# Expert attention over picked (query, expert) pairs in eleven tiles of 128, instead of every query with every expert

## Chip, cores and metric

One Trainium2 chip, all 8 cores. Each core takes one half of one batch row: 256 of its own queries (512 tokens of context for keys and values). No core talks to another. The metric is the device time of the slowest core, in microseconds.

## The reference, cut to what matters

The whole is a cross attention, a mixture of eight attention experts, a second cross attention and a sign-weight network, each added to x. The change is in the mixture:

```python
def _L0_ffn_ref(x, rW1, rb1, ln_g, ln_b, rW2, rb2, qW, qb, kW, kb, vW, vb, oW, ob):
    ...
    probs = jax.nn.softmax(logits, axis=-1)
    tp, ti = jax.lax.top_k(probs, TOP_K)              # TOP_K = 2 of NE = 8
    tp = tp / tp.sum(-1, keepdims=True)
    expert_mask = (jax.nn.one_hot(ti, NE, dtype=probs.dtype) * tp[..., None]).sum(-2)
    gates = jnp.moveaxis(expert_mask, -1, 0)
    def expert_step(acc, params):
        q = (x @ qw.T + qb_).reshape(B, S, H, Dh).transpose(0, 2, 1, 3)   # H = 16, Dh = 16
        k = ...; v = ...                                                  # all 512 tokens
        p = jax.nn.softmax(jnp.einsum('bhqd,bhkd->bhqk', q, k) * scale, axis=-1)
        o = jnp.einsum('bhqk,bhkd->bhqd', p, v)
        o = o.transpose(0, 2, 1, 3).reshape(B, S, E) @ ow.T + ob_
        return (acc + o * g[..., None], None)
```

A query's gate is zero for six of the eight experts, so only 512 of a core's 2048 (query, expert) pairs reach the output.

## The kernel before, in words

`build` runs stages one after the other: `prepare_stage`, `context_attention` (the first attention), `expert_stage`, `second_attention`, `sign_stage`. Each is a block with one program per engine: PE (TensorE), DVE (VectorE), ACT (ScalarE), POOL (GpSimd) and SP, whose queue issues all transfers. The change is in `expert_stage` (L954 to L1590), in `ExpertWeights` (L879) and in the plan (L772 to L858).

The expert stage works expert by expert. For expert m: `project` (L1239) makes q (256 queries) and k (512 tokens) as three float32r products each (high and low parts of weight and x); ACT takes them out of PSUM twice (`project_taken`, L1364), `split_parts` (L1034) on POOL makes three bfloat16 parts, and SP lays the parts out as 96 rows per head (`move_split`, L1071: six transfers for q, six for k). `maxima` (L1184, a = 0 to 15) multiplies one pair of heads for 128 queries with all keys, 2 matmuls of 512 columns into a pair of PSUM banks, and DVE reduces 128x1024 scores to two maxima each (L1422). `split_max` (L1425) on DVE cuts the maxima into three bfloat16 parts, `row_max` (L1229) turns them, ACT copies them (L1392), and `move_max` (L1084) puts them as three more rows under q. `attend` (L1199, a = 0 to 15) multiplies four heads' keys (128 of them) with 256 queries, 4 matmuls of 256 columns, and ACT takes the exponential of 128x1024 (L1337). `values` (L1214) multiplies with the values, in four 32-column tiles of the array side by side. After four k-steps `evacuate` and `move_out` bring numerators and denominators to SBUF; DVE takes the reciprocal (L1443), POOL normalises and adds the bias (L1045), `add` (L1290) multiplies with the output weights as three products and DVE adds gate times result to x (`added_up`, L1454).

So one unit of the stage is a maxima, a values and an attend step, 16 per expert and 128 in all. The order is written out by hand: `PLAN` gives sixteen slots of a round, `AFTER` puts the other steps behind slots, `PLACED` places the router and the first projections, and every engine walks `ALL_STEPS` (L846) and issues only its own kinds, in that order. Units use three pairs of PSUM banks in turn (`SLOTS`); `project`, `project_v`, `row_max`, `add`, `gates`, `bias` share bank 7 (`SH`), each waiting until what was in it before has been taken (`shared`, L1130). The router's twelve small DVE steps lie among the units of experts 0 and 1.

`keep_busy` (L112) issues dummy matmuls while PE would wait.

## Time and profile before

| what | value |
|---|---|
| times of three runs | 434.5, 434.24, 431.58 us; median 434.24 |
| span of the profiled execution, slowest core (core 3) | 432.2 us |
| spans of the eight cores | 426.7 to 432.2 us |
| mean granted TensorE clock, both dies | 0.982 of full speed |

The profiled execution's own time is not listed apart from the three; its span, from the first to the last instruction of core 3, is 432.2 us, and what lies around a span is the difference of some 2 us to the median. A row of the profile names a line, an engine, the operation, output and input, and how often it ran, then busy time and the mean of one. A timeline row begins with start and duration in us; square brackets give the idle time before it and what ended it.

### The profile page before, as it was taken

How to read it: one execution, taken by the hardware profiler on the slowest of the kernel's cores; microseconds unless marked ns; L12 is line 12 of the kernel's file. 1: busy time of each engine (PE TensorE's matmuls, PEld its weight loads, DVE VectorE, ACT ScalarE, POOL GpSimd, SP SyncE). 2: the span in 40 equal slices, each digit the busy share in tenths (PEclk: the TensorE clock that was granted, in tenths of full speed). 3: DMA queues.
4: the chain of work that ended last, by engine and by line, in shares of the span. 5: the costliest groups of instructions: out<-in, count | busy, mean ns of one | idle time of the engine just before them, and what ended most of it. 6: DMA issues, size and time to landing. Idle time of an engine off the chain costs nothing. (4 is left out here: it accounts for less than half of the span.)

```text
span 432.2 us, 8005 instructions; the slowest of 8 cores (426.7 to 432.2 us)
## 1 busy us (share of the span) xinstructions
PE 394.2 (91%) x3130; PEld 250.8 (58%) x3130; DVE 308.2 (71%) x426; ACT 247.1 (57%) x366; POOL 183.3 (42%) x175
## 2 busy tenths in 40 slices
PE   2978895969999999999999999999999989998997
PEld 2627684747444545455455445545534535988897
DVE  3479773595889888869878777877888793564414
ACT  1314641226776776777777678577576586145422
POOL 0059230752723375377458349429222221030235
PEclk9999999597999999999999999999999999999999
DMA  6770008607127226422621711702610400000000
GB/s 146 188 260 16 2 9 216 186 17 216 38 70 198 82 65 163 121 85 87 186 80 36 204 51 55 192 19 83 169 42 14 143 19 26 14 2 2 2 0 26
DMA packets 27247, 38.10 MB, mean 88 GB/s; under 512 B 4337, under 2 KB 16969, under 8 KB 27081
## 3 DMA queue, kind: packets, MB, share of 16 engines
q1 hardware_dynamic: 27209, 37.58, 30.6%
q8 instruction: 25, 0.41, 0.4%
q14 instruction: 13, 0.11, 0.1%
HBM read 13.90 MB, written 0.26 MB: 33 GB/s over the span
## 5 line engine op out<-in xcount | busy, mean ns | idle before, releaser
L1422 DVE TENSOR_REDUCE experts_nmx<-ps 128x2 f32<-128x1024 f32 x128 | 154.0, 1219 | 38.7 <-PE ps L1194 37.7
L1342 ACT ACTIVATE experts_prob<-ps 128x1024 f32<-128x1024 f32 x128 | 131.2, 1026 | 51.3 <-PE ps L1209 50.0
L1224 PE MATMUL ps<-experts_prob,experts_vs 128*32 128x256 f32 x1024 | 81.8, 391 | 1.0 <-ACT experts_out_sb L1402 0.8
L1209 PE MATMUL ps<-experts_qs,experts_ks 99*128 99x256 bf16 x512 | 78.5, 276 | 1.1 <-DVE experts_nmx L1422 1.1
L1194 PE MATMUL ps<-experts_ks,experts_qs 96*128 96x512 bf16 x256 | 79.3, 394 | 0.0
L1209 PEld LDWEIGHTS ps<-experts_qs,experts_ks 99*128 99x128 bf16 x512 | 40.0, 98 | 56.7 <-issue 40.1
L1224 PEld LDWEIGHTS ps<-experts_prob,experts_vs 128*32 128x32 f32 x1024 | 20.2, 107 | 52.5 <-issue 44.5
L117 PE MATMUL ps<-main_const 128*128 128x128 f32 x366 | 49.5, 286 | 1.2 <-PEq L955 0.6
L117 PEld LDWEIGHTS ps<-main_const 128*128 128x128 f32 x366 | 47.0, 201 | 4.2 <-issue 3.1
L1443 DVE RECIPROCAL experts_nd<-experts_nd 128x256 f32<-128x256 f32 x16 | 27.9, 1742 | 2.4 <-DMA experts_nd<-experts_out_sb 2.4
L1040 POOL TENSOR_TENSOR experts_parts_q<-experts_raw_q,experts_parts_q 128x512 bf16<-128x512 f32 x7 | 8.2, 1168 | 45.1 <-ACT experts_raw_q L1376 45.1
L1194 PEld LDWEIGHTS ps<-experts_ks,experts_qs 96*128 96x128 bf16 x256 | 21.3, 101 | 8.9 <-ACT experts_prob L1342 2.9
L1048 POOL TENSOR_TENSOR experts_nd<-experts_nd 128x256 f32<-128x256 f32 x14 | 10.5, 749 | 37.0 <-DVE experts_nd L1443 37.0
L1257 PE MATMUL ps<-expert_weights_xh,expert_weights_w_high 128*128 128x256 f32 (+1 forms) x64 | 18.9, 377 | 6.2 <-ACT experts_raw_q L1376 5.9
L926 POOL TENSOR_TENSOR expert_weights_w_low<-expert_weights_w_raw,expert_weights_w_high 128x1024 fp32r<-128x1024 f32 x8 | 19.8, 2479 | 10.6 <-ACT expert_weights_w_high L920 10.6
L1745 POOL TENSOR_TENSOR sign_hp<-sign_hf,sign_hp 128x256 fp32r<-128x256 f32 x16 | 12.1, 774 | 26.4 <-DVE sign_hp L1735 26.4
L1056 POOL TENSOR_SCALAR experts_nd<-experts_nd,expert_weights_vb 128x256 f32<-128x256 f32 x14 | 13.2, 945 | 22.6 <-PE ps L1307 21.4
L1271 PE MATMUL ps<-expert_weights_wv_high,expert_weights_xh 128*128 128x256 f32 x64 | 20.2, 316 | 0.0
L1040 POOL TENSOR_TENSOR experts_parts_k<-experts_raw_k,experts_parts_k 128x512 bf16<-128x512 f32 x14 | 16.3, 1163 | 7.3 <-ACT experts_raw_k L1379 7.3
L1402 ACT COPY experts_out_sb<-ps 128x256 f32<-128x256 f32 x32 | 11.9, 372 | 12.8 <-PE ps L1224 12.8
L1271 PE MATMUL ps<-expert_weights_wv_low,expert_weights_xh 128*128 128x256 f32 x64 | 18.6, 290 | 0.0
L1271 PE MATMUL ps<-expert_weights_wv_high,expert_weights_xl 128*128 128x256 f32 x64 | 18.5, 289 | 0.0
(248 smaller groups left out, 644.8 us busy)
## 6 DMA issues: line engine op xcount, KB each, us to landing
experts_ks<-experts_parts_k SPq DMA_DIRECT2D x48, 256.0 KB, 4.3
experts_qs<-experts_parts_q SPq DMA_DIRECT2D x48, 128.0 KB, 2.3
expert_weights_w_raw<-in_e_qk SPq DMA_DIRECT2D x8, 512.0 KB, 4.1
experts_nd<-experts_out_sb SPq DMA_DIRECT2D x64, 64.0 KB, 1.9
expert_weights_wv<-in_e_v SPq DMA_DIRECT2D x8, 256.0 KB, 2.8
expert_weights_wo<-in_e_o SPq DMA_DIRECT2D x8, 256.0 KB, 5.1
signs_k<-in_k SPq DMA_DIRECT2D x1, 1024.0 KB, 7.3
expert_weights_w_raw<-in_a SPq DMA_DIRECT2D x2, 512.0 KB, 4.6
```

Source lines behind the costliest of these rows:

```text
L117: nc.tensor.matmul(t.ps[:, bank, 0:P], t.ident, t.ident, start=True, stop=True)
L926: nc.gpsimd.tensor_tensor(self.w_low[m % 2][:], self.w_raw[m % 2][:], self.w_high[m % 2][:].bitcast(F32), ALU.subtract)\
L1040: does.tensor_tensor(mid, raw, high, ALU.subtract)
L1056: biased = does.tensor_scalar(whole, whole, vb[:, m, c:c + 1], None, ALU.add)
L1194: last = nc.tensor.matmul(pair_of("maxima", m, a)[:, j, :], qs[m % QK_DEEP][0:SPLIT_ROWS, 2 * pair + j, q * P:(q + 1) * P], ks[m % QK_DEEP ...
L1209: last = nc.tensor.matmul(pair_of("attend", m, a)[:, j, p * SQ:(p + 1) * SQ], ks[m % QK_DEEP][:, G4 * g + h, k * P:(k + 1) * P], qs[m % QK ...
L1224: last = nc.tensor.matmul(OUT[32 * j:32 * (j + 1), :], vs[m % 2][:, k, G4 * g + j, :, :].rearrange("p d a -> p (d a)"), prob[:, k, j, :], ...
L1257: last = nc.tensor.matmul(out, w[:, col:col + P], x[:, kc, 0:n], start=part == 0 and kc == 0, stop=part == 2 and kc == KC - 1)
L1271: last = nc.tensor.matmul(SH[:, tile * D:(tile + 1) * D], x[:, kc, tok:tok + P], w[:, kc * D:(kc + 1) * D], start=kc == 0 and part == 0, s ...
L1342: nc.scalar.activation(prob[:, k, :, :].rearrange("p (j h) n -> p j (h n)", j=2), pair_of("attend", m, a), ACT.Exp, scale=DH ** -0.5).then ...
L1422: nc.vector.tensor_reduce(nmx[:, q, 2 * pair:2 * pair + 2], pair_of("maxima", m, a), AX.X, ALU.max, negate=True)\
L1443: nc.vector.reciprocal(nd[c][:, 1, :], nd[c][:, 1, :]).then_inc(inverse, 1)
```

## The change

The router runs first. Its mask of two experts per query is summed on PE (`ranks`: a strict triangle of ones times the mask) to give each query a rank within its expert. An expert's first 128 queries form tile m = 0 to 7; at most three experts can have more than 128 of the 256 queries, and their rest forms the tiles 8 to 10 (`picks` finds on DVE which expert each of these has). So there are always M = 11 tiles of 128 slots, whatever the data.

For each tile, `select` makes a one-hot matrix on DVE, `gather` multiplies the normalised queries with it on PE (`t.own`, 4 products), `project_q` multiplies with the expert's q weights (4 float32 products, where q had 12 float32r ones of 256 columns), and at the end `output` (2 products of 256 columns) and `scatter` (2 products with a transposed one-hot, `slot_rows`) bring the result back to the queries. Keys and values stay dense: each of the eight experts projects all 512 tokens as before, both now into a pair of banks. For the extra tiles they must be had again, so `save_k` and `save_v` write every expert's k parts (3 transfers, 768 KB) and values (1 MB) to DRAM on SP's queue, and `gather_k`, `gather_v`, `load_q`, `load_o` fetch those of the picked experts by indirect transfers that POOL issues.

A tile has eight units: `maxima` two heads with 512 keys as before, `attend` eight heads of 128 queries (8 matmuls of 128 columns, 8 weight loads), `values` eight heads of 128 queries. A round has eight slots, and attend runs one slot ahead of its round, values one behind. What is float32 at the output is no longer split in high and low parts. The first two tiles' projections, the router and the first gather stand in a list `START` ahead of all units; the dummy matmuls beside the first projections are gone. In `second_attention` and `sign_stage` nothing changes.

```diff
+TOP, T = 2, P
+EXTRA = (SQ * TOP - E) // T
+M = E + EXTRA
...
+def round_plan(n):
+    plan = {s: [("maxima", n + 1, s)] for s in range(STEPS)}
+    for s in range(STEPS):
+        for kind, at in ("values", s - 1), ("attend", s + 1):
+            tile, a = n + at // STEPS, at % STEPS
+            plan[s].append((kind, tile, a))
+            if kind == "values" and a % TK == TK - 1:
+                plan[s] += [("evacuate", tile, a // TK), ("move_out", tile, a // TK)]
+    plan[0] += [("row_max", n, 1), ("max_taken", n, 1), ("move_max", n, 1), ("project", n + 2, 0), ("project_taken", n + 2, 0),
+                ("split_k", n + 2, 0), ("select", n + 2)]
+    plan[1] += [("project", n + 2, 1), ("project_taken", n + 2, 1), ("split_k", n + 2, 1), ("gather", n + 2), ("gathered", n + 2), ("gather_v", n + 1)]
+    plan[2] += [("project_q", n + 2), ("q_taken", n + 2), ("split_q", n + 2), ("norm", n - 1, 1), ("gather_k", n + 2)]
+    plan[3] += [("project_v", n + 1, 0), ("max_split", n + 1, 0), ("move_k", n + 2)]
+    plan[4] += [("project_v", n + 1, 1), ("values_taken", n + 1), ("row_max", n + 1, 0), ("max_taken", n + 1, 0),
+                ("move_max", n + 1, 0), ("output", n - 1), ("output_taken", n - 1), ("move_q", n + 2), ("save_v", n + 1)]
+    plan[5] += [("split_w", n + 3), ("scatter", n - 1), ("added_up", n - 1), ("save_k", n + 2)]
+    plan[6] += [("load_kv", n + 5), ("load_q", n + 4), ("load_o", n + 1)]
+    plan[7] += [("max_split", n + 1, 1), ("norm", n, 0)]
+    return [step for s in range(STEPS) for step in plan[s]]
...
+STATIC = ("project", "project_taken", "split_k", "move_k", "save_k", "project_v", "values_taken", "save_v", "split_w", "load_kv")
+LATE = ("gather_k", "gather_v")
+def exists(kind, m):
+    return 0 <= m < (E if kind in STATIC else M) and (kind not in LATE or m >= E)
+ROUTE_STEPS = 10
+PICK_STEPS = 7
+CHOICE = 2 * ROUTE_STEPS
+START = [("load_kv", 2), ("load_kv", 3), ("route_hidden", 0), ("project", 0, 0), ("project_taken", 0, 0), ("split_k", 0, 0), ("route_norm", 0),
+         ("route_turn", 0), ("project", 0, 1), ("project_taken", 0, 1), ("split_k", 0, 1), ("route_logits", 0),
+         ("route", 0, 0), ("route", 0, 1),
+         ("project_v", 0, 0), ("project_v", 0, 1), ("values_taken", 0), ("save_v", 0)]
+START += [("route", 0, i) for i in range(2, ROUTE_STEPS)]
+START += [("split_w", 2), ("move_k", 0), ("project", 1, 0), ("project_taken", 1, 0), ("split_k", 1, 0),
+          ("project", 1, 1), ("project_taken", 1, 1), ("split_k", 1, 1),
+          ("ranks", 0), ("select", 0), ("gather", 0), ("gathered", 0), ("project_q", 0), ("q_taken", 0), ("split_q", 0), ("move_q", 0), ("load_q", 2),
+          ("project_v", 1, 0), ("project_v", 1, 1), ("values_taken", 1), ("save_k", 0), ("split_w", 3),
+          ("gates_made", 0), ("move_k", 1), ("save_v", 1), ("save_k", 1)]
+BEHIND = {
+    ("maxima", 0, 5): [("gates", 0), ("gates_kept", 0)],
+    ("maxima", 0, 7): [("bias", 0), ("bias_added", 0)],
+    ("maxima", E, 1): [("load_w1", 0)],
+    ("values", M - 1, STEPS - 1): [("evacuate", M - 1, 1), ("move_out", M - 1, 1), ("context", 0)],
 }
...
+for i in range(PICK_STEPS):
+    BEHIND.setdefault(("attend", 0, 1 + i), []).append(("picks", 0, i))
+for j in range((M + 1) // 2):
+    BEHIND.setdefault(("attend", max(2 * j, 1), 3), []).append(("slots", j))
...
+def all_steps():
+    steps, placed = list(START), set(START) | {step for steps in BEHIND.values() for step in steps}
+    for n in range(-1, M + 1):
+        for step in round_plan(n):
+            if step not in placed and exists(*step[:2]):
+                steps.append(step)
+                steps += BEHIND.get(step, [])
...
+HOLDS = {"maxima": 3, "attend": 3, "project": 5, "project_v": 5}
+SLOT_LIST = [s for s in ALL_STEPS if s[0] in ("maxima", "attend") or (s[0] in ("project", "project_v") and s[2] == 0)]
...
+def pair_slots():
+    until, user, slots, before = [0] * 3, [None] * 3, {}, {}
+    for i, step in enumerate(SLOT_LIST):
+        pair = min(range(3), key=lambda p: (until[p], p))
+        slots[step], before[step] = pair, user[pair]
+        until[pair], user[pair] = max(i, until[pair]) + HOLDS[step[0]], step
+    return slots, before
+SLOTS, SLOT_BEFORE = pair_slots()
+QK_DEEP, V_DEEP, ROWS_DEEP = 3, 2, 4
...
+        V_WIDTH = 2 * TK * D
+        k_kept = nc.dram_tensor("k_kept", (E * DH * KEPT, HE * S), BF16, kind="Internal").ap()
+        v_kept = nc.dram_tensor("v_kept", (E * P, V_WIDTH), F32, kind="Internal").ap()
...
+            def move_k(r, m):
+                if m >= QK_DEEP:
+                    r.wait(scores, step_count(m - QK_DEEP, STEPS - 1))
+                    r.wait(k_saved, k_saved_count(m - QK_DEEP))
+                r.wait(k_raw, two_count(m, 1))
+                move_parts(r, ks[m % QK_DEEP], parts_k, K_PARTS, (k_low, two_count(m, 1)), k_moved)
...
+            def save_k(r, m):
+                r.wait(k_moved, moved_count(m))
+                r.wait(k_saved, k_saved_count(m - 1))
+                kept = k_kept[m * DH * KEPT:(m + 1) * DH * KEPT, :]
+                for g in range(KEPT):
+                    sp.dma_start(kept[g::KEPT, :], ks[m % QK_DEEP][g:SPLIT_ROWS:len(K_PARTS), :, :].rearrange("r h n -> r (h n)"))\
+                        .then_inc(k_saved, 16)
+            def save_v(r, m):
+                r.wait(v_taken, m + 1)
+                r.wait(v_saved, v_saved_count(m - 1))
+                sp.dma_start(v_kept[m * P:(m + 1) * P, :], values[m % V_DEEP][:]).then_inc(v_saved, 16)
+            def move_out(r, m, c):
...
+            def gather(r, m):
+                shared(r, "gather", m)
+                pe.wait_ge(selected, m + 1)
+                for c in range(KC):
+                    for k in range(TQ):
+                        last = nc.tensor.matmul(SH[:, c * T:(c + 1) * T], t.own[:, k, c * P:(c + 1) * P], sel[:, k, :],
+                                                start=k == 0, stop=k == TQ - 1)
+                last.then_inc(misc_made, 1)
+            def project_q(r, m):
+                shared(r, "project_q", m)
+                pe.wait_ge(xs_taken, m + 1)
+                pe.wait_ge(*wq_loaded(m))
+                for c in range(KC):
+                    for kc in range(KC):
+                        col = (c * KC + kc) * P
+                        last = nc.tensor.matmul(SH[:, c * T:(c + 1) * T], wq[m % 2][:, col:col + P], xs[:, kc, :],
+                                                start=kc == 0, stop=kc == KC - 1)
+                last.then_inc(misc_made, 1)
...
+                if c == 0:
+                    pair_free(r, "project", m, 0)
+                    r.wait(weights.w_split, m + 1)
+                out = pair_of("project", m, 0)[:, c, :]
+                products = [(w_high[m % 2], xh), (w_high[m % 2], xl), (w_low[m % 2], xh)]
...
+                for part, (w, x) in enumerate(products):
+                    for kc in range(KC):
+                        col = (c * KC + kc) * P
+                        last = nc.tensor.matmul(out, w[:, col:col + P], x[:, kc, :], start=part == 0 and kc == 0,
+                                                stop=part == 2 and kc == KC - 1)
+                last.then_inc(k_made, 1)
...
+                for h in range(HC):
+                    j, p = divmod(h, HC // 2)
+                    last = nc.tensor.matmul(pair_of("attend", m, a)[:, j, p * T:(p + 1) * T],
+                                            ks[m % QK_DEEP][:, HC * c + h, k * P:(k + 1) * P],
+                                            qs[m % QK_DEEP][:, HC * c + h, :], start=True, stop=True)
...
+            def output(r, m):
+                shared(r, "output", m)
+                pe.wait_ge(*wo_loaded(m))
+                for c in range(KC):
+                    pe.wait_ge(normed, two_count(m, c))
+                    last = nc.tensor.matmul(SH[:, 0:D], nd[m % 2][c][:, 0, :], wo[m % 2][:, c * D:(c + 1) * D],
+                                            start=c == 0, stop=c == KC - 1)
                 last.then_inc(misc_made, 1)
...
+            def scatter(r, m):
+                if m == M - 1:
+                    keep_busy(nc, t, 5, 2)
+                shared(r, "scatter", m)
+                pe.wait_ge(y_taken, m + 1)
+                pe.wait_ge(slots_made, m // 2 + 1)
+                for k in range(TQ):
+                    last = nc.tensor.matmul(SH[:, k * D:(k + 1) * D], slot_rows[:, m % ROWS_DEEP, k * P:(k + 1) * P], ys[:],
+                                            start=True, stop=True)
+                last.then_inc(misc_made, 1)
...
+            def q_taken(r, m):
+                r.wait(misc_made, misc_count("project_q", m))
+                if m:
+                    r.wait(q_low, m)
+                if m == E:
+                    act.wait_ge(extra_picked, 1)
+                r.wait(q_moved, moved_count(m - 1))
+                for out in (parts_q[:, 0], raw_q):
+                    for c in range(KC):
+                        last = nc.scalar.activation(out[:, c, :], SH[:, c * T:(c + 1) * T], ACT.Identity, bias=qb[:, c, m:m + 1])
+                last.then_inc(q_raw, 1)
...
+            def values_taken(r, m):
+                r.wait(v_made, 2 * (m + 1))
+                if m >= V_DEEP:
+                    r.wait(summed, step_count(m - V_DEEP, STEPS - 1))
+                    r.wait(v_saved, v_saved_count(m - V_DEEP))
+                if m < V_DEEP:
+                    r.wait(v_ones, m + 1)
+                nc.scalar.copy(values[m % V_DEEP][:].rearrange("p (c n a) -> p c n a", c=2, a=2)[:, :, :, 0],
+                               pair_of("project_v", m, 0)).then_inc(v_taken, 1)
...
+            def gather_k(r, m):
+                r.wait(k_saved, k_saved_count(E - 1))
+                r.wait(k_fetched, fetched_count(m - 1))
+                r.wait(scores, step_count(m - QK_DEEP, STEPS - 1))
+                fetch(ks[m % QK_DEEP][0:SPLIT_ROWS, :, :].rearrange("r h n -> r (h n)"), k_kept, k_row[0:SPLIT_ROWS, m - E:m - E + 1], k_fetched)
...
```

## Rows read from the trace of the kernel before

**Rows 1.** The page, part 1: the slowest core and busy time per engine.
```profile
span 432.2 us, 8005 instructions; the slowest of 8 cores (426.7 to 432.2 us)
PE 394.2 (91%) x3130; PEld 250.8 (58%) x3130; DVE 308.2 (71%) x426; ACT 247.1 (57%) x366; POOL 183.3 (42%) x175
```

**Rows 2.** The line of attend: duration ns min/median/max, first and last start.
```profile
L1209 PE MATMUL ps<-experts_qs,experts_ks x512: 270/273/421, 102.1 to 363.0; 99*128 99x256 bf16 x171
```

**Rows 3.** Windows, one round of sixteen units (busy us per engine, PEclk, DMA share, GB/s).
```profile
200.47:235.33 34.86, 34.05 (x296) 18.26 (x288) 27.72 (x29) 25.42 (x35) 20.58 (x21) 1.00 0.40 115
```

**Rows 4.** Timeline of PE, a unit without other work (start, duration).
```profile
116.13 0.60 PE L1194 MATMUL ps<-experts_ks,experts_qs 96*128 96x512 bf16 x2
116.66 0.64 PE L1224 MATMUL ps<-experts_prob,experts_vs 128*32 128x256 f32 x8
117.23 0.61 PE L1209 MATMUL ps<-experts_qs,experts_ks 99*128 99x256 bf16 x4
117.68 0.60 PE L1194 MATMUL ps<-experts_ks,experts_qs 96*128 96x512 bf16 x2
```

**Rows 5.** Groups by line, of a unit and of what stands beside it.
```profile
L1422 DVE TENSOR_REDUCE experts_nmx<-ps 128x2 f32<-128x1024 f32 x128 | 154.0, 1219 | 38.7 <-PE ps L1194 37.7
L1342 ACT ACTIVATE experts_prob<-ps 128x1024 f32<-128x1024 f32 x128 | 131.2, 1026 | 51.3 <-PE ps L1209 50.0
L1443 DVE RECIPROCAL experts_nd<-experts_nd 128x256 f32<-128x256 f32 x16 | 27.9, 1742 | 2.4 <-DMA experts_nd<-experts_out_sb 2.4
L1432 DVE CAST experts_nms<-experts_nmx 128x16 bf16<-128x16 f32 x16 | 5.9, 371 | 0.5
L1433 DVE TENSOR_TENSOR experts_nm_rest<-experts_nmx,experts_nms 128x16 f32<-128x16 f32 x16 | 13.1, 819 | 0.5
L1434 DVE CAST experts_nms<-experts_nm_rest 128x16 bf16<-128x16 f32 x16 | 7.5, 469 | 0.6
L1435 DVE TENSOR_TENSOR experts_nms<-experts_nm_rest,experts_nms 128x16 bf16<-128x16 f32 x16 | 8.2, 515 | 0.6
L1379 ACT ACTIVATE experts_parts_k<-ps,expert_weights_qkb 128x512 bf16<-128x512 f32 x16 | 11.0, 688 | 12.5 <-PE ps L1257 11.4 <-DMA experts_ks<-experts_parts_k 1.1
L1040 POOL TENSOR_TENSOR experts_parts_k<-experts_raw_k,experts_parts_k 128x512 bf16<-128x512 f32 x14 | 16.3, 1163 | 7.3 <-ACT experts_raw_k L1379 7.3
```

**Rows 6.** Timeline of PE, two projections, the context keys and the last output.
```profile
88.27 0.63 PE L1257 MATMUL ps<-expert_weights_xl,expert_weights_w_high 128*128 128x512 f32 x2
88.74 0.62 PE L1257 MATMUL ps<-expert_weights_xh,expert_weights_w_low 128*128 128x512 f32 x2
...
201.59 0.28 PE L1271 MATMUL ps<-expert_weights_wv_high,expert_weights_xl 128*128 128x256 f32 x1
201.71 0.28 PE L1271 MATMUL ps<-expert_weights_wv_low,expert_weights_xh 128*128 128x256 f32 x1
...
366.10 1.10 PE L1281 MATMUL ps<-main_ctxnT,expert_weights_w_raw 128*128 128x64 f32 x8
372.87 1.89 PE L1307 MATMUL ps<-expert_weights_wo,experts_nd 128*128 128x256 f32 x8
```

**Rows 7.** Weight loads of attend (bf16) and of the context keys (f32).
```profile
L1209 PEld LDWEIGHTS ps<-experts_qs,experts_ks x512: 95/98/152, 101.7 to 362.9; 99*128 99x128 bf16 x171
...
L1281 PEld LDWEIGHTS ps<-main_ctxnT,expert_weights_w_raw x8: 186/192/192, 366.1 to 366.9; 128*128 128x128 f32 x8
```

**Rows 8.** The start of the stage: timeline, and the line of maxima.
```profile
70.45 3.88 SPq L1082 DMA_DIRECT2D experts_ks<-experts_parts_k  x6
74.53 0.84 ACT L1376 ACTIVATE experts_parts_q<-ps,expert_weights_qkb 128x256 bf16<-128x256 f32 x2 [9.96 <-DMA experts_qs<-experts_parts_q]
...
L1194 PE MATMUL ps<-experts_ks,experts_qs x256: 377/381/650, 81.3 to 347.2; 96*128 96x512 bf16 x128
```

**Rows 9.** Transfers: the queue, and issues by tile (KB each, us to landing).
```profile
q1 hardware_dynamic: 27209, 37.58, 30.6%
experts_ks<-experts_parts_k SPq DMA_DIRECT2D x48, 256.0 KB, 4.3
```

More of the change, by code:

```diff
@@ L44 @@
 MAX_ROWS = SPLIT_ROWS + NPARTS
+KEPT = 3
+K_SOURCE = [K_PARTS.index(part) for part in K_PARTS]
 def bcast(ap, axis, n):
@@ L78 @@
 NCONST = sum(w for _, w in CONST_WIDTHS)
+AWAY = 512.0
+SLOT_WIDTHS = (("lower", 2 * P), ("count", T), ("before", E * E), ("expert", E), ("extra", EXTRA), ("row", 1), ("key_row", 1),
+               ("slot", 1), ("late_slot", 1))
+SLOT_CONST = {name: slice(sum(w for _, w in SLOT_WIDTHS[:i]), sum(w for _, w in SLOT_WIDTHS[:i + 1]))
+              for i, (name, _) in enumerate(SLOT_WIDTHS)}
+NSLOT_CONST = sum(w for _, w in SLOT_WIDTHS)
 class Scope:
@@ L793 @@
-LEAD = 5
-LAG = 2
-PLAN = []
-for slot in range(STEPS):
-    PLAN += [("maxima", 1, slot)]
-    for kind, ahead in ("values", LEAD - LAG), ("attend", LEAD):
-        later, at = divmod(slot + ahead, STEPS)
-        PLAN += [(kind, later, at)]
-        if kind == "values" and at % TK == TK - 1:
-            PLAN += [("evacuate", later, at // TK), ("move_out", later, at // TK)]
-    PLAN += AFTER.get(slot, [])
-ROUTE_STEPS, ROUTE_FROM = 12, STEPS - 4
-THIRD = ("maxima", 0, 12), ("maxima", 0, 14), ("maxima", 1, 0)
@@ L829 @@
 for k in range(EARLY_SIGNS):
-    PLACED["attend", E - 1, LEAD + k] = [("signs", E - 1, k)]
-OWN_PLACE = [step for steps in PLACED.values() for step in steps]
-def round_steps(n):
-    steps = []
-    for kind, ahead, *arg in PLAN:
-        step = (kind, n + ahead, *arg)
-        if 0 <= n + ahead < E and step not in OWN_PLACE:
-            steps += PLACED.get(step, []) + [step]
-    return steps
-ROUNDS = range(-3, E + 2)
-ALL_STEPS = [s for n in ROUNDS for s in round_steps(n)]
-MISC = ("row_max", "project", "add", "project_v", "gates", "bias")
@@ L849 @@
[L849 to L858 removed]
+    BEHIND.setdefault(("maxima", M - 1, k), []).append(("signs", 0, k))
+def all_steps():
[5 more added lines that the diff above has]
+                steps += BEHIND.get(step, [])
+    return steps
@@ new lines @@
+ALL_STEPS = all_steps()
+assert len(set(ALL_STEPS)) == len(ALL_STEPS)
+MISC = ("row_max", "gather", "project_q", "slots", "output", "scatter", "gates", "bias")
+MISC_LIST = [s for s in ALL_STEPS if s[0] in MISC]
+MISC_AT = {step: i for i, step in enumerate(MISC_LIST)}
+HOLDS = {"maxima": 3, "attend": 3, "project": 5, "project_v": 5}
[7 more added lines that the diff above has]
+    return slots, before
@@ L876 @@
 QW = 4 * KC * P
+KW = KC * KC * P
 class ExpertWeights:
@@ L1037, in split_parts, with value_columns @@
+        pair_freed = {"maxima": lambda m, a: (maxed, step_count(m, a)), "attend": lambda m, a: (exped, step_count(m, a)),
+                      "project": lambda m, a: (k_raw, two_count(m, 1)), "project_v": lambda m, a: (v_taken, m + 1)}
+        def value_columns(m, k, h):
+            start = 2 * (k * D + h * DH)
+            return values[m % V_DEEP][:, start:start + 2 * DH]
+        def split_parts(r, does, steps, raw, parts, low_sem):
             high, mid, low = (parts[:, i] for i in range(NPARTS))
-            r.wait(raw_ready, project_count(m, a))
@@ new lines, in project_v @@
+            def project_v(r, m, half):
+                if half == 0:
+                    pair_free(r, "project_v", m, 0)
+                    r.wait(weights.w_split, m + 1)
+                out = pair_of("project_v", m, 0)[:, half, :]
+                products = [(xh, w_high[m % 2]), (xl, w_high[m % 2]), (xh, w_low[m % 2])]
+                for tile in range(2):
+                    tok = (2 * half + tile) * P
+                    for kc in range(KC):
+                        for part, (x, w) in enumerate(products):
+                            last = nc.tensor.matmul(out[:, tile * D:(tile + 1) * D], x[:, kc, tok:tok + P],
+                                                    w[:, KW + kc * D:KW + (kc + 1) * D],
+                                                    start=kc == 0 and part == 0, stop=kc == KC - 1 and part == 2)
+                last.then_inc(v_made, 1)
@@ L1230, in row_max @@
                 shared(r, "row_max", m, c)
[L1231 removed]
+                r.wait(max_split, two_count(m, c))
                 if m == 0 and c == 0:
                     pe.wait_ge(ident_set, 1)
[L1234 to L1237 removed]
@@ L1262, in project_v @@
[L1262 to L1274 removed]
+                nc.tensor.matmul(SH[0:NPARTS * HC, 0:T], nms[:].rearrange("p a h -> p (a h)"), ident[:],
+                                 start=True, stop=True).then_inc(misc_made, 1)
@@ L1559, in _ @@
             nc.vector.tensor_copy(ident[:], t.ident).then_inc(ident_set, 1)
-            Rounds(dve, {"maxima": maxima, "max_split": split_max, "split_qk": split_qk, "norm": norm, "added_up": added_up,
-                         "signs": signs_made, "context": context,
+            dve.wait_ge(weights.small_in, weights.small_count)
+            step(nc.vector.tensor_copy(lower[:], slot_const("lower")))
+            Rounds(dve, {"maxima": maxima, "max_split": split_max, "select": select, "gathered": gathered, "slots": slots,
+                         "norm": norm, "added_up": added_up, "signs": signs_made, "context": context,
```

750 lines of the change are left out of this document (354 added, 396 removed).

## The prediction

> **What bounds the kernel now.** First the page's part 1: PE is busy for 394.2 of 432.2 us, DVE for 308.2, ACT for 247.1 [rows 1]. Then where the expert stage's units lie: attend runs from 102.1 to 363.0 us, so 261 us, 60% of the span, are sixteen-unit rounds [rows 2]. One round, from one transfer of the maxima to the same one an expert later, is 34.86 us: PE 34.05, DVE 27.72, ACT 25.42, POOL 20.58, DMA share 0.40 [rows 3]. PE sets the end there. The timeline shows what a unit costs on PE from start to start: maxima 0.53, values 0.57, attend 0.45, together 1.55 us [rows 4]. Sixteen make 24.8; the other 10 of the round are projections, output and small products. In a unit DVE needs 1.22 us and ACT 1.03 [rows 5], so both follow PE. In the chain of waits' place I use the groups by line, since an engine that never idles has no chain to follow.
>
> **The units.** Before 128, after 11 x 8 = 88, each with the same 128x1024 scores for DVE and ACT. Maxima is the same pair of matmuls, 0.53. Values has the same columns in total, half as long and twice as many, with 32-column weights: 0.57 again. Attend has the same 1024 columns but eight weight loads, not four. That can't be quicker than 0.45, as the columns remain. The other end: the context keys' eight float32 matmuls stream only 64 columns each, and the eight take 1.10 us with a tail of 0.28 for the last, so 0.117 each; with so few columns it is the load that paces them [rows 6]. Eight of these would be 0.94. But a bfloat16 load lasts 98 ns where that float32 load lasts 192 [rows 7]; by that ratio it is 0.060 each, 0.48 per attend. I take 0.48, since it is the same kind of load, and a unit of 1.58. The Trainium skill speaks against this ("TensorE: Matmul & The Clock Gate", section "Back-to-back issue gap"): in its words a stream of load and matmul pairs with N=128 sustains about 81 ns per matmul. By it attend would be 0.65, a unit 1.75. No row here has bfloat16 loads before 128 columns, so neither is shown.
>
> **A static round** (tile n attends, tile n + 1 has its maxima, k of tile n + 2 and v of n + 1 are projected). Eight units 12.6. K: 12 matmuls of 512 columns, a pair each 0.47: 2.8. V: 24 of 256 at 0.12: 2.8 [rows 6]. Gather and q projection: 8 float32 instructions each (a float32 product is two), 0.117: 1.9. Output and scatter: 4 of 256 columns each; the eight of the last output took 1.89, some 0.21 each: 1.7 [rows 6]. Two row_max and the slots' products, an estimate from their columns at the pace above: 0.4. PE's sum is 22.2.
>
> To this come PE's waits, which I get by walking the eight slots in the written order.
> (a) In slot 0 row_max of the second half waits for DVE's last reduction and max_split: 1.22 plus four small instructions whose means add up to 2.17 [rows 5], 3.4 us, beside which PE has three steps of 1.58 and the next maxima of 0.53, less what ran before. 0.8; and since DVE then still has a reciprocal (half of 1.74) and the reduction of that maxima, while the projection holds one of the three bank pairs, the next maxima waits 0.5.
> (b) In slot 4 `output` waits for bank 7, until ACT has copied the row_max. In the list `values_taken` (1024 elements, like an exponential 1.03) stands before this copy, and project_v just before row_max. So 1.5 us in which PE has nothing.
> (c) The next round's first maxima needs move_q, which SP issues after move_max: six issues at 3.88/6 = 0.65 [rows 8] and a landing of 2 to 4 us. By the walk it lands within 0.5 us of being needed: 0 here, a rival below.
> A static round is 22.2 + 2.8 = 25.0. DVE in it: 8 x 1.22 + 2 x 2.17 + 2 x 0.87 + some 2 of select, gathered, slots and added_up = 17.9, hidden. ACT some 16, POOL 14, hidden.
>
> **All rounds.** Round 0 has no output and scatter (-1.7) but the picks, some twenty DVE instructions of which a part shows (+0.7): 24. Rounds 1 to 5: 125. Round 6 without a k projection: 22.2. Rounds 7 to 9 without either: PE 16.6, but DVE's 17.9 and the same waits of (a) and (b) in fewer steps: 20 each, 60; here the indirect transfers have a whole round to land. Round 10: seven units of attend and values that ACT paces, 1.2 each: 8.5. Sum 240, against 261 now.
>
> **The start.** This is dearer. Before, the first maxima start at 81.3 [rows 8]. After, no query can be used until the router, the ranks, the gather and a q projection are through, and the list puts tile 1's keys before tile 0's queries on ACT and POOL. Walk: the blocks change at 59 as before; the router's first half and tile 0's projections take ACT to 70.7, POOL's split (three of 1.16 per chunk [rows 5]) to 74.4. SP issues save_v of 1 MB at 73.7, then six k moves of 256 KB: 2.6 MB. At the pace of the whole queue, 37.58 MB in 30.6% of the span, 284 GB/s [rows 9], that is 9.2 us: landed at 83, in line with the 4.3 from issue to landing [rows 9]. Already before, an ACT copy of the next q waits 9.96 us, until 74.53, for such moves to land [rows 8]. Only then may ACT write tile 1's keys: four copies at 0.6 (0.69 each, overlapped [rows 5]), 85.4. POOL then has 7.0 us for their splits, 91.2, and 1.8 to 2.2 for tile 0's q, 93.4. Three last q moves and their landing: 98. The ranks chain on DVE (some 25 instructions of 0.2 us) ends before 83 and is hidden by this. From 98, eight reductions of 1.22, one max_split and two gathers make 14 us; beside it SP waits for tile 1's k before save_k and issues move_max and then move_q of tile 1 behind it, and 1.8 MB more of saves lie ahead in the queue. Round 0 starts at about 115. Before, attend's first round starts at 102.1 [rows 2]. So the start costs 13.
>
> **The end of the stage.** The last reciprocal is half (-0.9), the output one product for two (-0.9), then an ACT copy (+0.5), two scatter products (+1.1) and a normalisation on POOL in place of DVE (+0.2): 0. The rest of the kernel is as before.
>
> **Sum.** Last attend at 115 + 240 = 355, now 363: 8 us less. The profiled span 432.2 becomes 424; the median shown lies 2.0 above that span, so 426 us. Own range of this case 414 to 438.
>
> **Rivals.**
> A, slower: attend is paced by its eight weight loads. For it: one row in which the load and not the columns set the pace. Against it: bfloat16 loads last half as long. The price is at most 0.46 x 88 = 40, so 466 at worst; the kernel is no faster than before from 8/88 = 0.09 us more per attend, 71 ns per matmul. At half of the price 446. By the page's 81 ns: 0.17 x 88 = 15, 441.
> B, same or slower: SP's queue and its transfers set the round. Saves, gathers and smaller q moves take 38.1 MB to some 61 MB; a static round moves 5 MB in 25 us, 200 GB/s, 70% of the 284 above, where now it is 0.40 [rows 3]. SP has 25 issues at 0.65, 16 us, and waits in between. Then (c) is not 0: from row_max in slot 4 over move_max, move_q and its landing to the next maxima, 1.5 to 2 us more in each of ten rounds: 443.
> C, faster: the waits (a) and (b) are mostly filled, as PE runs ahead, and the start is 5 us shorter: 6 x 22.7 + 21 + 3 x 18.6 + 8.5 = 222, and 426 - 18 - 5 = 403.
> That the change does less work than it says isn't a rival: the counts 88 and 11 are constants of the program.
>
> **How the numbers follow.** Forecast 0.42, C 0.20, A 0.20, B 0.18. Some 1% (4.3 us) is what a measurement of this kernel tells from no change. Faster: 0.32 of the forecast's 0.42, all of C, 0.01 of B: 0.53. Within 1%: 0.06 of the forecast, 0.04 of A, 0.04 of B: 0.14. Slower: the rest, 0.33. Range 403 to 456: from C to somewhat above A's half price; beyond it less than 2 in 10.
>
> **What would show it.** Right: 88 reductions and 88 exponentials of unchanged length; attend at 0.48 from start to start of its neighbours; a round of some 25 us with two PE gaps, before row_max (released by DVE) and before output (released by ACT's copy of the maxima); first maxima near 98 and first attend near 112. Wrong: attend above 0.57 (A); PE's idle before maxima released by a transfer of qs in every round, DMA share above 0.7 (B); rounds under 23.5 (C). Wrong altogether: an extra tile that waits for its gathered keys or values.

## The result and the profile after

The kernel after takes 463.44 us (median of five runs, 460.4 to 480.3), the kernel before 434.5 beside it; the ratio is 1.066, 95% interval 1.060 to 1.072. It is 6.6% slower, where 426 was forecast and 456 was the upper end of the range. The profiled execution took 460.4 us, with a span of 458.6 on core 3. In some executions of any kernel the cores of one die are slower; all ratios, and the times in the table of experiments, leave these executions out, and of e8_again one was left, so it has a time and no ratio.

The page of after, part 1, against [rows 1]:

```profile
span 458.6 us, 9119 instructions; the slowest of 8 cores (447.0 to 458.6 us)
PE 369.9 (81%) x3675; PEld 270.6 (59%) x3675; DVE 257.5 (56%) x471; ACT 198.3 (43%) x323; POOL 164.9 (36%) x178
```

PE has 24 us less to do, DVE 51, ACT 49, and the span is 26 longer. Busy time has become waiting, and some of the busy time left runs at a lower clock. The lines of maxima and attend show where it begins and ends, against [rows 2] and [rows 8]:

```profile
L1278 PE MATMUL ps<-experts_ks,experts_qs x176: 377/381/650, 97.2 to 377.8; 96*128 96x512 bf16 x176
L1292 PE MATMUL ps<-experts_qs,experts_ks x704: 216/219/314, 115.2 to 389.6; 99*128 99x128 bf16 x176
```

First maxima at 97.2, forecast 98. The last attend is at 389.6, forecast 355. Behind it come 69.0 us, where before it was 69.2: the end of the stage costs nothing, as forecast. So the whole miss lies between 97 and 390. I cut that at the second row_max of each round (line 1318), which stands in slot 0; rounds 0, 3, 4, and 6 to 8, in the columns of [rows 3]:

```profile
119.09:143.41 24.32, 20.94 (x240) 12.97 (x238) 19.84 (x42) 12.85 (x20) 9.91 (x11) 0.87 0.51 145
195.92:221.24 25.32, 23.10 (x272) 16.12 (x270) 14.64 (x24) 15.16 (x23) 13.18 (x14) 1.00 0.75 204
221.24:247.58 26.34, 23.42 (x276) 16.41 (x275) 16.95 (x26) 15.28 (x23) 14.84 (x16) 1.00 0.57 170
272.18:301.52 29.34, 21.89 (x265) 14.80 (x263) 16.59 (x27) 11.81 (x18) 6.83 (x12) 0.93 0.62 173
301.52:329.69 28.17, 21.06 (x236) 13.14 (x235) 15.23 (x23) 10.58 (x17) 7.05 (x11) 0.80 0.61 164
329.69:358.64 28.95, 19.63 (x239) 12.14 (x238) 16.19 (x23) 10.70 (x17) 7.05 (x11) 0.85 0.49 124
```

| stretch | forecast | measured |
|---|---|---|
| to the start of round 0 (forecast), to its cut (measured) | 115 | 119.1 |
| rounds 0 to 5 | 149 | 153.1 |
| round 6, 7, 8 | 22.2, 20, 20 | 29.3, 28.2, 29.0 |
| from there to the last attend | 28.5 | 31.0 |

The cut lies 1.0 us inside a round: round 0 starts at 118.1, with the first maxima of tile 1. So the start is 3 us over the forecast, and the last stretch 3.5. 24 of the 35 us are in rounds 6 to 8, and these have the least work of the rows shown. What PE waits for in all, by what ended the wait (us in total, times, longest):

```profile
PE ps L1278 <- DMA experts_qs<-experts_parts_q: 33.9, 8, 12.4
...
PE ps L1326 <- ACT experts_nm L1439: 7.8, 8, 1.1
PE ps L1292 <- DMA experts_qs<-experts_nm: 4.8, 4, 3.7
PE ps L1236 <- DVE experts_slot_rows L1499: 4.2, 5, 0.8
```

Of the 33.9, 12.4 are the start. The timeline of PE has the large ones of the rest:

```profile
296.18 0.62 PE L1292 MATMUL ps<-experts_qs,experts_ks 99*128 99x128 bf16 x8 [3.70 <-DMA experts_qs<-experts_nm]
298.57 1.03 PE L1278 MATMUL ps<-experts_ks,experts_qs 96*128 96x512 bf16 x2 [1.77 <-DMA experts_qs<-experts_parts_q]
...
326.74 1.03 PE L1278 MATMUL ps<-experts_ks,experts_qs 96*128 96x512 bf16 x2 [6.01 <-DMA experts_qs<-experts_parts_q]
...
355.70 1.03 PE L1278 MATMUL ps<-experts_ks,experts_qs 96*128 96x512 bf16 x2 [7.38 <-DMA experts_qs<-experts_parts_q]
```

The first line is an attend that waits for a move of the maxima; the three others are the first maxima of tiles 8, 9 and 10, the extra tiles. The row names the parts of q as the releaser. But the instruction waits for two things, its q and its keys. POOL's timeline shows when the keys of tile 9 are issued:

```profile
310.86 0.67 POOL L1058 TENSOR_TENSOR experts_parts_q<-experts_raw_q,experts_parts_q 128x256 bf16<-128x256 f32 x1 [8.40 <-ACT experts_raw_q L1421]
...
314.21 1.00 POOL L1702 DMA_INDIRECT experts_ks<-k_kept,experts_k_row  x1 [0.17 <-issue]
```

They are issued 12.7 us into a round that was to be 20 long, as POOL comes to them behind the split of q in slot 2, not because anything they need is missing (0.17 us idle). 96 rows of 16 KB are 1.57 MB. From 316 to 322 all transfers together move 241 GB/s at a share of 1.02. The list of issues has the median time to landing of all three key fetches. For the issues in 314.2 to 314.8 alone it has the one of tile 9, and for those in 318.8 to 319.35 the last of tile 9's six q parts (64 KB, issued at 318.81):

```profile
experts_ks<-k_kept,experts_k_row POOLq DMA_INDIRECT x3, 11.7
...
experts_ks<-k_kept,experts_k_row POOLq DMA_INDIRECT x1, 10.2
...
experts_qs<-experts_parts_q SPq DMA_DIRECT2D x1, 64.0 KB, 7.9
```

Time of issue and time to landing together: the keys land at 324.4, the last q part at 326.7, and PE starts at 326.74. So the profile names the releaser rightly. But a q part otherwise takes 2.0 us (median of all 66), and here the six take 7.9 to 10.5. The queues in 318 to 322, packets and MB, show what holds them:

```profile
q0 software_dynamic: 59, 0.97, 105.1%
q1 hardware_dynamic: 11, 0.01, 0.7%
```

q0 carries the indirect fetches and q1 what SP issues. The q parts stand behind the bytes of the keys. It is the same for tile 8 (keys at 295.8, last q part at 298.5) and tile 10 (353.4 and 355.7). Of the waits of 1.77, 6.01 and 7.38 us the keys' own landing explains 0, 3.7 and 5.1; the rest are the q parts that land behind them.

The size of a unit came out as shown here, to be read against [rows 4]:

```profile
217.82 0.60 PE L1278 MATMUL ps<-experts_ks,experts_qs 96*128 96x512 bf16 x2
218.35 0.64 PE L1308 MATMUL ps<-experts_prob,experts_values 128*32 128x128 f32 x16
218.93 0.62 PE L1292 MATMUL ps<-experts_qs,experts_ks 99*128 99x128 bf16 x8
```

Maxima 0.53, values 0.58, and attend 0.45 (from 192.25 to the maxima at 192.70, likewise 193.81 to 194.26): eight weight loads cost what four did.

### The profile page after: what moved, and what is told of

It reads as the page before. It is cut to its first block and busy times, and to the rows that moved or that the text cites. A ratio compares the mean times of both kernels' runs of the same rounds, so it can differ in the third digit from the quotient of the medians.

```text
span 458.6 us, 9119 instructions; the slowest of 8 cores (447.0 to 458.6 us)
## 1 busy us (share of the span) xinstructions
PE 369.9 (81%) x3675; PEld 270.6 (59%) x3675; DVE 257.5 (56%) x471; ACT 198.3 (43%) x323; POOL 164.9 (36%) x178
## 5 line engine op out<-in xcount | busy, mean ns | idle before, releaser
L1468 DVE TENSOR_REDUCE experts_nmx<-ps 128x2 f32<-128x1024 f32 x88 | 106.2, 1216 | 86.1 <-PE ps L1278 85.8
L1389 ACT ACTIVATE experts_prob<-ps 128x1024 f32<-128x1024 f32 x88 | 90.3, 1026 | 78.4 <-PE ps L1292 78.4
L1278 PE MATMUL ps<-experts_ks,experts_qs 96*128 96x512 bf16 x176 | 59.6, 425 | 34.5 <-DMA experts_qs<-experts_parts_q 33.9
L1292 PE MATMUL ps<-experts_qs,experts_ks 99*128 99x128 bf16 x704 | 57.5, 227 | 5.8 <-DMA experts_qs<-experts_nm 4.8
L1308 PE MATMUL ps<-experts_prob,experts_values 128*32 128x128 f32 x1408 | 60.4, 293 | 0.8 <-ACT experts_prob L1389 0.6
L1308 PEld LDWEIGHTS ps<-experts_prob,experts_values 128*32 128x32 f32 x1408 | 35.2, 114 | 40.9 <-issue 32.0
L1058 POOL TENSOR_TENSOR experts_parts_k<-experts_raw_k,experts_parts_k 128x512 bf16<-128x512 f32 x16 | 18.5, 1158 | 39.7 <-ACT experts_raw_k L1408 39.7
L1504 DVE RECIPROCAL experts_nd<-experts_nd 128x128 f32<-128x128 f32 x22 | 20.9, 948 | 12.7 <-DMA experts_nd<-experts_out_sb 12.7
L1326 PE MATMUL ps<-expert_weights_wo,experts_nd 128*128 128x256 f32 x44 | 13.2, 426 | 8.5 <-ACT experts_nm L1439 7.8
L1264 PE MATMUL ps<-expert_weights_w_high,expert_weights_xh 128*128 128x256 f32 x64 | 19.7, 308 | 0.0
L1061 POOL TENSOR_TENSOR experts_parts_k<-experts_raw_k,experts_parts_k 128x512 bf16<-128x512 f32 x16 | 18.5, 1159 | 1.3
```

Of the source, the lines that this page charges most:

```text
L1058: does.tensor_tensor(mid, raw, high, ALU.subtract)
L1061: does.tensor_tensor(low, raw, mid, ALU.subtract).then_inc(low_sem, 1)
L1264: last = nc.tensor.matmul(out[:, tile * D:(tile + 1) * D], x[:, kc, tok:tok + P], w[:, KW + kc * D:KW + (kc + 1) * D], start=kc == 0 and p ...
L1278: last = nc.tensor.matmul(pair_of("maxima", m, a)[:, j, :], qs[m % QK_DEEP][0:SPLIT_ROWS, 2 * a + j, :], ks[m % QK_DEEP][0:SPLIT_ROWS, 2 * ...
L1292: last = nc.tensor.matmul(pair_of("attend", m, a)[:, j, p * T:(p + 1) * T], ks[m % QK_DEEP][:, HC * c + h, k * P:(k + 1) * P], qs[m % QK_D ...
L1308: last = nc.tensor.matmul(OUT[32 * j:32 * (j + 1), u * T:(u + 1) * T], value_columns(m, k, HC * c + HC // 2 * u + j), prob[:, k, HC // 2 * ...
```

## The experiments

Theory: the keys' fetch for the extra tiles, issued late on POOL and long in the queue, sets rounds 6 to 8, by its own landing and by what it holds up. Rivals: the volume of all transfers wherever they are issued; the rounds' own chain with nothing to fill it; the moves of the q parts by themselves. All edits are on the kernel after. Ratios are to the kernel before, run beside each (some 433 us); 0.01 is 4.3 us. The times are medians.

| run | ratio | 95% interval | us |
|---|---|---|---|
| after | 1.066 | 1.060 to 1.072 | 463.4 |
| e1_keys_early | 1.049 | 1.042 to 1.055 | 451.9 |
| e2_queries_first | 1.044 | 1.040 to 1.049 | 451.5 |
| e3_maxima_copied_first | 1.056 | 1.051 to 1.062 | 457.8 |
| e4_busy | 1.064 | 1.059 to 1.070 | 459.9 |
| e12_busy_fewer | 1.055 | 1.051 to 1.059 | 457.2 |
| e5_no_fetch | 0.999 | 0.996 to 1.001 | 432.3 |
| e13_no_key_fetch | 1.000 | 0.997 to 1.003 | 433.7 |
| e6_no_saves | 0.987 | 0.982 to 0.992 | 426.7 |
| e7_w1_late | 1.023 | 1.015 to 1.030 | 444.5 |
| e8_together | 0.988 | 0.983 to 0.993 | 427.7 |
| e8_again | | | 427.7 |
| e9_keys_slot6 | 1.002 | 0.992 to 1.011 | 433.4 |
| e10_values_slot5 | 0.991 | 0.985 to 0.998 | 428.9 |
| e11_together_no_fetch | 0.954 | 0.950 to 0.958 | 413.6 |

**e1_keys_early.** POOL's order changes, that of every other engine stays.

```diff
-    plan[0] += [("row_max", n, 1), ...
+    plan[0] += [("gather_k", n + 2), ("row_max", n, 1), ...
-    plan[2] += [..., ("norm", n - 1, 1), ("gather_k", n + 2)]
+    plan[2] += [..., ("norm", n - 1, 1)]
```

> Only POOL's order changes: the indirect fetch of tile n+2's keys stands at the front of round n, not behind the split of q and a normalisation in slot 2. Theory (late issue): the three waits of 5.5, 6.0 and 7.4 us ahead of the first maxima of tiles 8 to 10 are the landing of these keys, 12 to 15 us after an issue that POOL reaches only in mid-round; issued 8 to 14 us earlier they land in time, the clock stays at its upper level, and the rounds 6 to 8 fall from 29.3, 28.2 and 29.0 us to about 23, 21 and 21: 463.4 becomes about 441. Rival (transfers set it): 1.5 MB of keys beside the other traffic take the whole round wherever they start, and the move of the maxima lands late behind them: 455 or more. Second rival (it is the q parts, as the profile names them as the releaser): no change, 463.

0.017 less, 7.5 us (11.5 by the medians), a third to a half of what was expected. Nothing of q was touched, and yet the last q part of tile 8 lands 1.9 us after its issue, where it took 8.1: alone the q parts were not late, but behind the fetch. Round 6 is at 22.9 as hoped, with a wait of 0.2 us ahead of tile 8's maxima. Rounds 7 and 8 are at 24.7 and 28.1 (core 1):

```profile
295.97:320.63 24.66, 18.54 (x237) 11.62 (x235) 16.61 (x26) 10.57 (x17) 9.21 (x14) 0.89 0.78 209
320.63:348.69 28.06, 21.93 (x240) 13.91 (x239) 13.06 (x21) 10.63 (x17) 4.94 (x7) 0.79 0.49 128
```

Attend now waits 2.88 at 314.8 for a move of the maxima, 6 KB, that SP had issued at 305.7: the rival of volume has its share, as a small move behind large ones. Tile 9's first maxima still waits 2.15 us for q parts, issued to landed 7.9 us, with its keys there 7.7 us before.

**e5_no_fetch, e13_no_key_fetch, e6_no_saves.** What the fetches and the saves cost in all. The steps are left out of the list, and the waits for them with them (LATE is `gather_k` and `gather_v`); the extra tiles then compute with stale keys or values. The diff is e5_no_fetch, e13_no_key_fetch has `gather_k` alone in LEFT_OUT, e6_no_saves also `save_k` and `save_v`:

```diff
+LEFT_OUT = LATE
...
-        keys_in = lambda m: (k_moved, moved_count(m)) if m < E else (k_fetched, fetched_count(m))
+        keys_in = lambda m: (k_moved, moved_count(min(m, E - 1)))
```

> Left out: the indirect fetches of keys and values for tiles 8 to 10, which use whatever lies in their buffers; the work of PE, DVE and ACT is the same. Theory: what rounds 6 to 8 take beyond PE's 20 to 22 us is the fetch, as a late landing and as traffic ahead of the small moves; rounds 6, 7 and 8 take 23, 21 and 21 us and the total is 441. Rival: it is these rounds' own chain (maxima, copy, move, reductions) that is long with no projections to fill it, and half the clock with it; then it is no quicker than the kernel with early keys, 453.

> Left out: the indirect fetch of the keys for tiles 8 to 10 alone, which use what lies in their buffers; the values are fetched. If the keys are what is waited for (1.5 of 2.5 MB, and issued late), most of the 29 us goes with them: 435. If the volume of both is the cause, 0.4 of it stays: 445.

> Left out: the fetches as in the run before, and save_k and save_v, 14 MB written to DRAM. Theory: the saves cost some 2 us at the start (1 MB ahead of tile 0's keys) and 0.3 a round: 4 us less than without the fetches alone, 437. Rival (SP's queue and the saves set the static rounds): 1.5 to 2 us a round, 12 us or more less, 429.

Without the fetches 0.067 less, 29 us, more than the 22 expected, and without the keys' alone 28.5: the values cost nothing that the intervals show while the keys do not stand beside them. The windows of e13_no_key_fetch, rounds 6 to 8:

```profile
271.50:294.37 22.87, 20.63 (x265) 14.27 (x263) 15.64 (x26) 11.94 (x19) 5.12 (x8) 1.00 0.41 126
294.37:312.40 18.03, 16.94 (x237) 11.03 (x235) 14.62 (x23) 10.55 (x17) 6.14 (x9) 1.00 0.64 199
312.40:332.43 20.03, 17.72 (x241) 11.37 (x239) 16.05 (x26) 10.67 (x17) 6.19 (x10) 1.00 0.31 100
```

22.9, 18.0, 20.0 against a forecast of 22.2, 20, 20: the work in these rounds was sized well, and their own chain isn't the cause. Nor are the q parts by themselves. Their moves, issued from 284 to 330, in after and in this run:

```profile
experts_qs<-experts_parts_q SPq DMA_DIRECT2D x12, 64.0 KB, 8.4
...
experts_qs<-experts_parts_q SPq DMA_DIRECT2D x18, 64.0 KB, 2.2
```

The saves, 14 MB, cost 0.012 more, 5 us. Where, the profiles do not show: the first maxima start at 94.3 without them, and at 96.2 to 102.3 in the profiles that keep them and have the same start. Rounds 2 to 4 are 25.2, 23.9 and 25.4; with the saves they are 25.2, 27.2 and 25.8 in e5_no_fetch, but 25.2, 23.8 and 26.0 in e1_keys_early. So the saves do not add 1.5 to 2 us to each static round.

**e7_w1_late**, on e1_keys_early. In round 7 the load of sign weights, 1 MB, lies among the fetches.

```diff
-    ("maxima", E, 1): [("load_w1", 0)],
+    ("maxima", M - 1, 7): [("load_w1", 0)],
```

> Keys fetched at the front of the round as in e1_keys_early, and the load of 1 MB of sign weights moved from round 7 to the last maxima. Theory (too many bytes in round 7): with 1 MB less beside 3 MB of fetches the move of tile 8's maxima lands in time, and 3 us go from round 7: 450 against 453. Rival: the fetches alone fill the queue, 453, or the load comes late for the next stage, 455.

0.026 below e1_keys_early, more than expected. The profile shows less of it: rounds 6 to 8 take 71.9 us in place of 75.7, and PE still waits 5.67 us for a move of the maxima at 309.5. So the direction holds and the size, 4 to 11 us, is not settled.

**e2_queries_first.** In START the group from `ranks` to `move_q` of tile 0 stands ahead of `project(1, 0)`.

> In the list START, tile 0's ranks, gather, projection and split of q stand ahead of tile 1's keys. Theory: tile 0's q is held up on ACT and POOL by tile 1's keys only; ACT copies it at 81, POOL has it split at 85, first maxima near 89 in place of 97.2, first attend at 106 in place of 115.2, total 454. Rival: tile 1's keys come as much later as tile 0's q comes earlier, so that the second tile's first maxima waits instead: 461 to 463.

0.022 less, 9.4 us. First maxima at 89.8, first attend at 105.9, where they were 97.2 and 115.2, and the second tile's first maxima waits 2.8 us where it waited 2.2: nearly nothing is given back. This part of the start was an order, not a need.

**e3_maxima_copied_first.** In slot 4 `row_max` and `max_taken` stand ahead of `values_taken`.

> In slot 4 the row_max product and ACT's copy of it stand ahead of ACT's copy of the values. Theory: the 1.13 us that PE waits ahead of each output product is ACT busy with the copy of the values; it goes in eight rounds, 463.4 becomes 455. Rival: the wait is the chain row_max, copy, semaphore itself, which remains, and the copy of the values holds its bank pair longer: 462 to 464.

0.010 less, 4.2 us, give or take 3.6 by the two intervals, half of what was expected. The wait ahead of the output product goes from 1.13 to 0.34 us: the chain itself remains. ACT in after:

```profile
160.84 1.06 ACT L1432 COPY experts_values<-ps 128x1024 f32<-128x1024 f32 x1 [0.39 <-PE ps L1264]
161.78 0.25 ACT L1439 CAST experts_nm<-ps 24x128 bf16<-24x128 f32 x1
```

and ACT in this run, where the copy of the maxima waits for PE and no longer for the values:

```profile
162.04 0.25 ACT L1439 CAST experts_nm<-ps 24x128 bf16<-24x128 f32 x1 [0.55 <-PE ps L1318]
162.20 1.06 ACT L1432 COPY experts_values<-ps 128x1024 f32<-128x1024 f32 x1
```

**e4_busy, e12_busy_fewer.** The granted clock is 0.80 and 0.85 in rounds 7 and 8, and 1.00 in rounds 2 to 5: it is at the lower of its two levels (1.2 GHz) behind the waits ahead of the extra tiles' maxima. In after PE is idle from 320.7 to 326.7, and the clock is 0.50 from 325 to 328. Over rounds 6 to 8 PE is busy for 62.6 us there and for 55.3 in e13_no_key_fetch, with the same steps and a clock of 1.00.

```diff
+                if m >= E and a == 0:
+                    pair_free(r, "maxima", m, a)
+                    keep_busy(nc, t, 2 * SLOTS["maxima", m, a], 8 if m == E else 26)
```

> Dummy matmuls (8, 26 and 26 of 128 columns) fill PE's waits ahead of the first maxima of tiles 8, 9 and 10; the waits remain. Theory: the waits cost twice, once as time and once because PE then runs some 9 us of each of the rounds 7 to 9 at half the clock; with the clock kept the rounds get 3 to 5 us shorter each, total 452. Rival: the clock's fall has another reason, no change or some us more: 463 to 465.

> The kernel after, with 6, 14 and 20 dummy matmuls ahead of the first maxima of tiles 8, 9 and 10, in place of 8, 26 and 26, whose 7.5 us for tile 9 reached some 5 us beyond the landing of its keys. If half the clock costs what tile 10's round lost in e4_busy (29.0 to 26.5 us), two or three rounds get 2 to 3 us shorter: 457. If it costs nothing, as PE waits for transfers anyway: 462 to 463.

e4_busy is inconclusive: no change in time with the clock at 0.94 and 1.00, but the dummies for tile 9 ran until 330.6, and the DMA share is 0.02 from 326 on, so the keys had landed. With fewer of them 0.011 less, 4.8 us, give or take 3 by the two intervals. The three rounds of its profile, of its slowest run, still sum to 86.0 us, as in after (86.5), only the ones that are long differ. That half the clock costs about 5 of the 29 is the best reading, and the 7.3 us more busy time fits it; which round gets them back is not shown.

**e8_together.** e7, e2 and e3, with `slots` behind attend 7 in place of 3, and `save_v(1)`, `save_k(1)` taken out of START into the plan's own places.

> All edits of order together: keys' fetch first on POOL, tile 0's queries ahead of tile 1's keys, row_max and its copy ahead of the values' copy, the slots' product in a later slot (PE waits 0.84 us for its copy five times), the sign weights later, saves of tile 1 behind the moves of its queries. If the gains add: 463.4 - 10 - 11 - 5 - 3 - 3 - 2 = 429, quicker than the kernel before (434). Rival: they overlap, as each wait that goes lets PE run into the next (transfers, DVE's reductions), 438 or more.

0.988 (0.983 to 0.993): 5 us faster than the kernel before, and 34 than after. `slots` of the first two tiles stays where it was. e7, e2 and e3 alone sum to 0.075, together with the small ones they are 0.078. They add, as far as intervals of 0.004 to 0.008 either way tell; that none hides another because they lie at different points of a line of waits is argued, not shown.

**e8_again, e9_keys_slot6, e10_values_slot5.** e8_together's round 8 is still 28.3 us long: SP issues a move of the maxima at 301.8, POOL had issued keys at 297.8 and values at 299.6, and attend starts at 312.3. e9 puts `gather_k(n + 3)` in slot 6, e10 `gather_v` in slot 5 as well.

> The kernel of e8_together once more, as the base of the two others: 426 to 429.

> On e8_together: the fetch of the keys of tile n+3 in slot 6 of round n, as soon as its buffer is free, in place of slot 0 of the next round. Theory: the 6 KB move of the maxima in slot 0 of round 8 lands 10.4 us after its issue because 2.5 MB of keys and values were issued 4 and 2 us before it; with the keys 5 us earlier it lands some 4 us sooner, round 8 falls from 28.3 to 24, total 424. Rival: keys and values together stay ahead of a move of the maxima all the same, 427.

> On e9: the fetch of the values in slot 5 in place of slot 1. Theory: keys and values are then never one behind the other in front of a move of the maxima, which waits for at most 1 MB; rounds 7 to 9 at 20 to 22, total 420. Rival: the values come after the point in slot 1 of the next round where they are needed (6 us from issue to landing, some 9 to have), or push the move of slot 0 instead: 426 or more.

e8_again gave 427.65. Neither of the others is faster. In e10's profile the wait has only changed its round: attend waits 4.77 us at 288.5 and 2.22 at 313.3 for a move of the maxima, behind the keys without the values.

```profile
277.27:304.68 27.41, 20.66 (x236) 12.85 (x234) 14.92 (x25) 10.61 (x17) 7.54 (x12) 0.81 0.59 148
304.68:329.79 25.11, 21.15 (x240) 13.51 (x238) 13.37 (x24) 10.56 (x17) 5.53 (x8) 0.80 0.54 141
```

My theory that it takes keys and values one behind the other fell. 1.57 MB is enough, and every round has two such moves, so I see no slot for the keys without one of them close behind.

**e11_together_no_fetch.** On e8_together.

> On e8_together: left out are the indirect fetches of keys and values for tiles 8 to 10, which use what lies in their buffers. Theory: with the order mended the fetches still cost what stands in e8_together's trace as waits for the move of the maxima and as half the clock behind them, some 12 us: 428 becomes 415, with rounds 7 to 9 at 18 to 20. Rival: by now the fetches are hidden and DVE's reductions and the projections' order set these rounds, 425 or more.

0.954, 413.6 us: the fetches still cost 15 us in the mended order. 413.6 is what this plan takes if the extra tiles' keys and values cost nothing.

## Why the prediction was wrong

- **The step that failed** is "Rounds 7 to 9 without either: ... 20 each, 60; here the indirect transfers have a whole round to land", with round 6 at 22.2 beside it. They had not a whole round: the step stood in slot 2, behind `split_q` in POOL's order, and I had not taken the time of that point (11 to 13 us into the round) nor put 1.57 MB at a rate. Both were to be had: 1.57 MB at the 284 GB/s of [rows 9] is 5.5 us alone, and the round has other bytes. The keys landed 10.2 to 12.2 us after their issue, and the q parts issued behind them took 8 to 11 us in place of 2; PE waited 1.8, 6.0 and 7.4 us ahead of tiles 8, 9 and 10, and 3.7 for a move of the maxima. e13_no_key_fetch prices the step at 28.5 us: without it the kernel takes 433.7, where 426 was forecast. The prediction named its own refutation, "an extra tile that waits for its gathered keys or values", but gave it neither a chance nor a price, so the range could not reach it.
- **Rival B** (SP's queue and transfers) was nearest, at 443 and 0.18, but for another place: 1.5 to 2 us in each of ten rounds. The first maxima waited 2.2 and 2.5 us in rounds 0 and 1, under 1 in 2 to 5, and e6_no_saves gives the saves 5 us in all. Its sign, idle time ahead of maxima that a transfer of q ends, did come in the rounds of the extra tiles, by way of the fetch.
- **Rival A** is refuted. Attend takes 0.45, so 56 ns for each load and matmul of 128 columns, where I took 0.48. The Trainium skill ("TensorE: Matmul & The Clock Gate", "Back-to-back issue gap") states some 81 ns for such a pair; this case's trace does not agree, and the measurement decides.
- **Rival C**: its filled waits did not come by themselves. The output wait was 1.13 (forecast 1.5), the waits of (a), forecast 0.8 and 0.5, were 0.2 and 0.4 in two of the rounds 1 to 5 and nothing in the others; in their place stood 0.84 ahead of project_q, for the slots' product and DVE's 0.75 us behind it, which I had not seen.
- **The static rounds**, forecast 25.0, are 25.7 on average over rounds 1 to 5 (128.8 / 5), round 1 with 26.9 being at a clock of 0.93. Their parts: PE is busy for 23.1 in round 3 (22.2 forecast) and waits for 2.2 (2.8 forecast), two small errors of opposite sign.
- **The start** was mis-sized by 3 us. The first maxima came at 97.2 (98 forecast), by the mechanism given: ACT stands 9.94 us until 83.4 for the moves of tile 0's keys, and POOL splits tile 1's before tile 0's q. From there to the first attend it took 18.0 us, where 14 were forecast, and round 0 starts at 118.1, not 115; 2.2 us of this are a wait for tile 1's q parts. That the first attend is 13.1 later than before, at 115.2 against 102.1, matches the +13 by luck: that figure was for the start of round 0, and attend was forecast near 112. That much of the start was avoidable I had not weighed (e2).
- **The end**, forecast 0, is -0.2.

## What to carry to other kernels

For a transfer that is to be hidden, write down the time of its issue on the engine that issues it, the bytes over the rate, and the time of its need; "a round" is not a time. Fewer units make a round shorter, and the transfers that it must hide do not shrink with it. And where an instruction waits for several things, look up when each of them landed, and what stood in the queues ahead of the last: here the releaser named was the right one, and was itself held up by the fetch. Taking out the suspected transfer alone (e13) showed both.

## What was not expected of the hardware

- A move of 6 KB behind 2.6 MB on another queue (e8_together): issued at 301.8, its waiter started at 312.3, 10.4 us later, with the DMA share at 0.94 to 0.98 until 310. In after, from 318 to 322, the indirect queue moved 0.97 MB and SP's 0.01, with four to six q parts of 64 KB issued and not landed. Here an issue on one queue did not overtake the bytes of the other.
- The indirect fetch is hardly slower than a plain transfer. The two queues of after, packets, MB and the share of 16 engines over 458.6 us, give 284 GB/s for SP's transfers and 261 for the indirect ones, worked out as MB over share and span. It costs POOL 1.0 us to issue.

```profile
q1 hardware_dynamic: 33643, 49.17, 37.7%
q0 software_dynamic: 1248, 9.44, 7.9%
```

- Eight bfloat16 matmuls of 128 columns with eight loads take the 0.45 us of four of 256 with four.
